# Cross-attention and routed FFN on one core: context loads reordered, value projections gathered at the start

## The chip, the core and the metric

The kernel runs on one core of one Trainium2 chip. The metric is the device time of one execution in microseconds (us), lower is better. The kernel before has a median of 1193.41 us in three runs (1193.36 to 1198.24). All trace times below count from the start of the profiled execution's span.

TensorE does the matrix products (PE in the profile, its weight loads PEld), VectorE is DVE, ScalarE is ACT, GpSimd is POOL, and SyncE (SP) issues most DMAs. ScalarE issues some DMAs too, in program order with its own work (ACTq).

## The reference, cut to what matters

```python
# x: (4, 1024, 256), context: (4, 77, 192), mask: (4, 77), 16 heads of 16 columns
def xattn(x, context, context_mask, Wq, Wk, Wv, Wo):
    q = (x @ Wq)            # per head
    k = (context @ Wk)
    v = (context @ Wv)
    scores = einsum('bhid,bhjd->bhij', q, k) * hd ** -0.5
    scores = where(context_mask, scores, -max)
    attn = softmax(scores)
    return einsum('bhij,bhjd->bhid', attn, v).reshape(B, N, DIM) @ Wo

x = x + xattn(layernorm(x), ctx_768, mask, Wq, Wk, Wv, Wo)
x = x + ffn(layernorm(x))   # a shared SwiGLU of width 1024 and 7 routed ones, top 2 of 7 per token
```

## The kernel before, in words

The 4096 tokens are 32 tiles of 128 rows, 8 tiles to a batch. **Phase A** is the attention, the first 250 us or so; after it come 16 shared FFN blocks of 256 tokens and then the routed ones. Phase A is a software pipeline written out by hand: every engine has its own function `step(s, has, tile)`, called for i = -2, -1, 0, 1, ... (VectorE and GpSimd start at -3), and `tile(o)` is i + o. In one step TensorE works on several tiles at once: `score` of tile i+1 (L523), `score_T` and `subtract_top` of tile i (L531, L538), `attend` of tile i-1 (L547), transposes of normalised rows (L566), of the row maxima (L633) and of outputs (L637), the `query` product of tile i+2 (L554), and the output product of tile i-2 (L660). Engines run their own instruction streams in order and meet at counting semaphores, so an instruction that waits holds up all that stands behind it on its engine.

**The start.** ScalarE issues five DMAs at L745 to L749: the mask broadcast to all partitions (`mask_s`), the key weights (`raw`), the context (`context`, a part of `routes`), the mask with keys on partitions (`mask_k`) and the value weights (`context` again). SyncE loads the first tiles of x and the constants at the same time. TensorE runs 12 products of zeros (`fill_time`, L497), waits for the key weights and context (`ld_keys`), and computes all keys (L504, four products of 308 columns). It then transposes the first normalised tile, computes its query (L554), and runs four more products of zeros before `score` of tile 0 and six after it. The products of zeros write a PSUM bank that nobody reads.

**Keys and masks on VectorE.** `key_masks` (L930 to L937) needs `mask_s`; `mean_keys`, `fill_keys` and `part_heads` (L951 to L967) need the key products, run for batch 0 first and for batches 1 to 3 in the steps of tiles 0, 1 and 2. `norm_stats` (L980, L983) gives the layer norm statistics, `qT` is copied at L1050, the four maxima of a tile are taken at L989, and L992 and L994 form `top`.

**Values.** The values of batch b are projected by TensorE at the end of the step with tile(1) = b (`project_values`, L510: two products of 256 columns, the contraction of 192 cut into 128 and 64). VectorE then lays them out for that batch (`lay_values`): one multiplication with the key mask (L974) and one copy of the mask as the column that makes the softmax sum (L976). `score_T` of tile b waits for that (`dv_vals`), because the values lie in PSUM bank 6, which `score_T` overwrites. So the first four steps of the pipeline each carry a projection on TensorE and a layout on VectorE. VectorE's step of tile 0 also holds `value_masks` (L941, L942) and `late_constants` (L918 to L922), which casts constants for the router that are first used at tile 8 and later.

Of the kernel before, what the change touches and what calls it, by code (L numbers as in the profile page):

```python
# [80 lines left out]
def program(nc, x, ctx_w, mask, mask_t, experts, consts, token_no, pads, out):  # L81
# [5 lines left out]
    with ExitStack() as stack:  # L87
# [124 lines left out]
        dv_vals, dv_minus, po_clear = (sem(n) for n in ("dv_vals", "dv_minus", "po_clear"))  # L212
        dv_masked = sem("dv_masked")
        ld_xa, ld_xr = sems("ld_xa", UNROLL), sems("ld_xr", 2)
# [274 lines left out]
        def _(pe):  # L489
# [18 lines left out]
            def project_values(b):  # L508
                for k, kp in ((0, P), (1, DC - P)):
                    last = mm(ps[0:M, S0 + 2, 0:D], ctx_s[0:kp, k, cut(b * M, M)], wv_s[0:kp, k, :],  # L510
                              start=k == 0, stop=k == 1)
                last.then_inc(pe_vals, 1)
# [56 lines left out]
            def step(s, has, tile, batch):  # L569
                if has(1):  # L570
                    pe.wait_ge(dv_qt, tile(1) + 1)
                    if tile(1) % (TILES // B) == 0:
                        pe.wait_ge(dv_keys, min(2, batch(1) + 1))
                    if has(-2):
                        pe.wait_ge(dv_norm, tile(-2) + 1)
                    if has(-3):
                        pe.wait_ge(dv_ont, tile(-3) + 1)
                    if has(0):
                        pe.wait_ge(ac_top, tile(0) + 1)
                    score(batch(1), (s + 1) % 2)  # L580
                    if tile(1) == 0:
                        fill_time(6)
                if has(0):
                    if tile(0) < B:
                        pe.wait_ge(dv_vals, tile(0) + 1)
                    if tile(0) == 0:
                        pe.wait_ge(dv_minus, 1)
                        pe.wait_ge(dv_masked, 2)
                    if has(-1):
                        pe.wait_ge(ac_exp, 4 * tile(-1) + 4)  # L590
                    if has(-3):
                        pe.wait_ge(dv_x1, tile(-3) + 1)
                    score_T(batch(0), s % 2)
                    pe.wait_ge(ac_top, tile(0) + 1)
                    subtract_top()
# [50 lines left out]
                if has(2):  # L646
                    pe.wait_ge(ac_rows, tile(2) + 1)
                    query()
                    if tile(2) == 0:
                        fill_time(4)  # L650
                if has(-2):
# [9 lines left out]
                    last.then_inc(pe_wo, 1)  # L661
                if has(1) and tile(1) < B:
                    if tile(1) == 0:
                        pe.wait_ge(ld_values, 16)
                    else:
                        pe.wait_ge(ac_exp, 4 * tile(0) + 3)
                    project_values(tile(1))

# [75 lines left out]
        def _(ac):  # L744
            ac.dma_start(mask_s[:], mask.rearrange("b k -> (b k)").unsqueeze(0).partition_broadcast(P)).then_inc(ld_mask, 16)  # L745
            ac.dma_start(raw[:, cut(0, 2 * D)], ctx_w[:, cut(2 * B * M, 2 * D)]).then_inc(ld_keys, 16)
            ac.dma_start(context[:, 0:2 * B * M], ctx_w[:, 0:2 * B * M]).then_inc(ld_keys, 16)
            ac.dma_start(mask_k[0:M, :], mask_t).then_inc(ld_mask_k, 16)
            ac.dma_start(context[:, 2 * B * M:], ctx_w[:, KEY_COLS:]).then_inc(ld_values, 16)  # L749
# [10 lines left out]
            def step(s, has, tile):  # L760
# [26 lines left out]
                if has(1):  # L787
                    ac.wait_ge(pe_top, tile(1) + 1)
                    copy(top_T, ps[:, G0 + 3, 0:P]).then_inc(ac_top, 1)
                if has(0):  # L790
                    soften(2, s % 2)
# [104 lines left out]
        def _(dv):  # L896
# [42 lines left out]
            def value_masks():  # L939
                dv.wait_ge(ld_mask_k, 16)  # L940
                link(V.tensor_copy(keep_k[0:M], mask_k[0:M]))  # L941
                link(V.tensor_tensor(keep_v[0:M], keep_k[0:M], none[0:M], ALU.max))  # L942

# [25 lines left out]

            def lay_values(b):  # L970
                if b == 0:
                    dv.wait_ge(po_clear, 1)
                dv.wait_ge(pe_vals, b + 1)
                V.tensor_scalar(vals[0:M, b, :, 0:HD], ps[0:M, S0 + 2, 0:D].rearrange("k (h c) -> k h c", h=H),  # L974
                                keep_v[0:M, b:b + 1], None, ALU.mult)
                V.tensor_copy(vals[0:M, b, :, HD], keep_v[0:M, b:b + 1].to_broadcast([M, H])).then_inc(dv_vals, 1)  # L976

# [18 lines left out]
            def step(s, has, tile):  # L996
# [8 lines left out]
                if has(1):  # L1005
                    maximum(tile(1) + 1)
                    if tile(1) == 0:
                        mean_keys(1, B - 1)
                        late_constants()
                    if tile(1) == 1:  # L1010
                        fill_keys(1, B - 1)
                    if tile(1) == 2:
                        part_heads(1, B - 1)
                if has(3):
                    n = tile(3) + 1
# [32 lines left out]
                if has(2):  # L1048
                    dv.wait_ge(pe_qp, tile(2) + 1)
                    V.tensor_copy(qT[:, s % 2, :], ps[:, G0 + 2, 0:D]).then_inc(dv_qt, 1)  # L1050
                if tile(1) == 0:
                    value_masks()
                if has(1) and tile(1) < B:
                    lay_values(tile(1))
                if has(-LX) and tile(-LX) >= GROUPED:
# [220 lines left out]
```

## Time and profile before

| | |
|---|---|
| median of three runs | 1193.41 us (1193.36 to 1198.24) |
| the profiled execution | 1193.05 us, of it 1191.3 us span |
| TensorE busy | 1151.4 us, 97% |
| VectorE, ScalarE, GpSimd busy | 589.4, 453.5, 360.0 us (49%, 38%, 30%) |
| phase A in the chain that ended last | to about 250 us |

The profiled execution is 0.36 us below the median. Its span leaves 1.75 us of its own time outside. A busy TensorE means that a product was in flight; products overlap, so the chain of work that ended last is the better view of what an extra product costs. In the chain each piece is what the next one waited for.

### The profile page before, as it was taken

The numbers are of one execution on the slowest core, as the hardware profiler recorded it, in microseconds if no ns is written. First come the engines' busy times: TensorE is split into PE (matmuls) and PEld (weight loads), VectorE is DVE, ScalarE is ACT, GpSimd is POOL, SyncE is SP. The second block draws the span as 40 slices with busy tenths as digits, with TensorE's granted clock in tenths as the row PEclk, the third lists the DMA queues.
The fourth block names the chain that finished last, engine by engine and source line by source line (L and its number), as shares of the span: only waits on it lengthen the run. The fifth ranks groups of instructions, "written<-read, shape, count | busy, mean of one in ns | idle before, by whom it ended". The sixth has DMA issues, their size and how long they took to land.

```text
span 1191.3 us, 30084 instructions
## 1 busy us (share of the span) xinstructions
PE 1151.4 (97%) x11646; PEld 1109.6 (93%) x11647; DVE 589.4 (49%) x1294; ACT 453.5 (38%) x810; POOL 360.0 (30%) x473
## 2 busy tenths in 40 slices
PE   7999999989999999999999999999999999999995
PEld 5788888789999999998999999999999999999995
DVE  5777777548334333353436454544345346334342
ACT  2576666545232322342324343323233225223221
POOL 1244444300777000022332322223323323323222
PEclk8999999989999999999999999999999999999998
DMA  3433332342521111114213242412114112112111
GB/s 106 161 108 102 103 108 87 108 175 73 117 45 36 53 53 40 39 41 138 35 31 101 63 128 33 128 31 35 31 22 141 27 26 35 27 26 35 26 27 18
DMA packets 66729, 81.00 MB, mean 68 GB/s; under 512 B 18136, under 2 KB 60632, under 8 KB 65624
## 3 DMA queue, kind: packets, MB, share of 16 engines
q1 hardware_dynamic: 48976, 41.13, 12.0%
q0 software_dynamic: 16160, 19.22, 10.2%
q10 hardware_dynamic: 1528, 19.75, 4.3%
q8 instruction: 45, 0.74, 0.3%
q14 instruction: 20, 0.16, 0.1%
HBM read 53.26 MB, written 27.03 MB: 67 GB/s over the span
## 4 chain that ended last, share of the span: by engine, by line
PE 89%; DMA 4%; issue 2%; DVE 2%; ACT 1%; POOL 1%; POOLq 0%; ACTq 0%; SPq 0%; DVEq 0%
PE ps L705 47%; PE ps L691 23%; PE ps L531 3%; PE ps L554 3%; PE ps L547 2%; PE ps L660 2%; PE ps L566 2%; PE ps L523 2%; DMA out_rows<-arena,rows_s 2%; PE ps L677 1%; PE ps L637 1%; DMA arena<-xT_d 1%; PE ps L538 1%; DMA routes<-in_ctx_w 1%; DVE w_lo L1125 1%
## 5 line engine op out<-in xcount | busy, mean ns | idle before, releaser
L705 PE MATMUL ps<-xT_hi,w_hi 128*128 128x256 f32 x1664 | 473.0, 284 | 4.2 <-DVE arena L1085 2.9
L705 PE MATMUL ps<-xT_lo,w_hi 128*128 128x256 f32 x1664 | 472.3, 284 | 0.0
L705 PE MATMUL ps<-xT_hi,w_lo 128*128 128x256 f32 x1664 | 472.1, 284 | 0.0
L821 ACT ACTIVATE arena<-ps 128x512 f32<-128x512 f32 x208 | 124.1, 597 | 534.9 <-PE ps L705 534.9
L705 PEld LDWEIGHTS ps<-xT_hi,w_hi 128*128 128x128 f32 x1664 | 320.7, 193 | 4.7 <-issue 2.2
L705 PEld LDWEIGHTS ps<-xT_lo,w_hi 128*128 128x128 f32 x1664 | 320.8, 193 | 0.1
L705 PEld LDWEIGHTS ps<-xT_hi,w_lo 128*128 128x128 f32 x1664 | 320.7, 193 | 0.0
L1085 DVE TENSOR_TENSOR arena<-arena,ps 128x512 f32<-128x512 f32 x208 | 142.8, 687 | 330.9 <-PE ps L705 327.4
L456 POOL DMA_INDIRECT out_rows<-arena,rows_s x74 | 119.4, 1613 | 432.7 <-DVE rows_s L1108 389.3
L691 PE MATMUL ps<-w_hi,hid_hi 128*128 128x256 f32 x832 | 239.3, 288 | 0.2 <-issue 0.2
L691 PE MATMUL ps<-w_lo,hid_hi 128*128 128x256 f32 x832 | 236.3, 284 | 0.0
L691 PE MATMUL ps<-w_hi,hid_lo 128*128 128x256 f32 x832 | 236.2, 284 | 0.0
L691 PEld LDWEIGHTS ps<-w_hi,hid_hi 128*128 128x128 f32 x832 | 160.3, 193 | 0.6 <-issue 0.6
L691 PEld LDWEIGHTS ps<-w_hi,hid_lo 128*128 128x128 f32 x832 | 160.3, 193 | 0.0
L691 PEld LDWEIGHTS ps<-w_lo,hid_hi 128*128 128x128 f32 x832 | 160.3, 193 | 0.0
L752 ACT ACTIVATE hid_hi<-arena 128x512 fp32r<-128x512 f32 x208 | 130.6, 628 | 59.4 <-DVE arena L1085 59.4
L1079 DVE TENSOR_TENSOR hid_lo<-arena,hid_hi 128x512 fp32r<-128x512 f32 x208 | 142.9, 687 | 5.2
L470 POOL DMA_INDIRECT arena<-xn_d,slots_g x72 | 75.8, 1053 | 174.2 <-DMA slots_g<-table_d 143.6
L446 POOL DMA_INDIRECT table_d<-pay,pos x64 | 66.6, 1040 | 73.1 <-DVE routes L1185 53.9
L1107 DVE TENSOR_SCALAR arena<-ps,slots_m 128x256 f32<-128x256 f32 x72 | 31.5, 479 | 110.6 <-PE ps L691 101.7
L989 DVE TENSOR_REDUCE smax<-ps 128x4 f32<-128x308 f32 x128 | 52.3, 471 | 9.6 <-PE ps L523 9.6
L405 POOL TENSOR_SCALAR mv<-mv 128x1 f32<-128x1 f32 x64 | 14.5, 226 | 124.6 <-DVE mv L983 124.6
(147 smaller groups left out, 1092.7 us busy)
## 6 DMA issues: line engine op xcount, KB each, us to landing
raw<-in_experts ACTq DMA_DIRECT2D x6, 3072.0 KB, 11.0
arena<-in_x SPq DMA_DIRECT2D x64, 128.0 KB, 2.5
raw<-in_experts SPq DMA_DIRECT2D x2, 3072.0 KB, 11.1
x_d<-x SPq DMA_DIRECT2D x32, 128.0 KB, 2.1
xn_d<-xn SPq DMA_DIRECT2D x32, 128.0 KB, 2.5
xT_d<-both_T SPq DMA_DIRECT2D x32, 128.0 KB, 2.2
arena<-xT_d SPq DMA_DIRECT2D x16, 256.0 KB, 2.9
arena<-x_d SPq DMA_DIRECT2D x16, 256.0 KB, 3.0
```

The source lines that it names most:

```text
L446: po.indirect_dma_start(out=table_d, out_offset=bass.IndirectOffsetOnAxis(ap=pos[:, k, t:t + 1], axis=0), in_=pay[:, k, t, :], in_offset=N ...
L456: po.indirect_dma_start(out=out, out_offset=bass.IndirectOffsetOnAxis(ap=rows_s[:, t:t + 1], axis=0), in_=y[:, t, :], in_offset=None, comp ...
L470: po.indirect_dma_start(out=xin[:, t, :], out_offset=None, in_=xn2_d, in_offset=bass.IndirectOffsetOnAxis(ap=slots_g[:, t, 0:1], axis=0)). ...
L531: mm(ps[0:M, S0 + j, cut(q * P, P)], keys[row_group(j), batch, q // 2, cut(q % 2 * M, M)], qT[row_group(j), slot, cut(q // 2 * P, P)], sta ...
L554: i = mm(ps[:, G0 + 2, cut(half * P, P)], wq_s[:, k, cut(half * P, P)], xnT[:, k, :], start=k == 0, stop=k == KT - 1)
L691: i = mm(ps[:, Y_BANK + t, 0:D], a[:, f, cut(t * P, P)], w[par][:, cut(o, D)], start=f == 0 and n == 0, stop=f == FT - 1 and n == 2)
L705: i = mm(ps[:, bank, cut(f * BLK, BLK)], w[par][:, cut(o, P)], a[:, k, :], start=k == 0 and n == 0, stop=k == KT - 1 and n == 2)
L752: return nc.scalar.activation(dst, src, ACT.Copy)
L821: nc.scalar.activation(gate[:, p % 2, :], ps[:, GATE + p % 2, :], ACT.Silu).then_inc(b_silu[p], 1)
L989: V.tensor_reduce(smax[:, j, :], ps[:, G0 + j, 0:4 * M].rearrange("p (q k) -> p q k", k=M), AX.X, ALU.max).then_inc(dv_max, 1)
L1079: V.tensor_tensor(hid_lo[:, pair, :], hid[:, pair, :], hid_hi[:, pair, :].bitcast(F32), ALU.subtract).then_inc(b_hlo[p], 1)
L1085: V.tensor_tensor(hid[:, cut(2 * p, 2), :].rearrange("p f n -> p (f n)"), gate[:, p % 2, :], ps[:, UP + p % 2, :], ALU.mult).then_inc(b_h[ ...
```

## The change

The change does five things:

1. ScalarE issues the key weights and the context first and the broadcast mask third.
2. `project_values` is called four times at the start: for batches 0 and 1 after the first `query`, in place of four products of zeros, and for batches 2 and 3 after `score` of tile 0, in place of six. The results of batches 0 and 1 go to bank 6, those of 2 and 3 to bank 7, two to a bank. The calls at the end of four steps are gone.
3. The multiplication with the mask goes from VectorE (one instruction in each of four steps) to ScalarE: four activations with a per-partition scale, in a row, after it has copied `top_T` of tile 0. `score_T` of tile 0 waits for all four (`ac_vals`).
4. The mask columns of all four batches are written by VectorE in one copy (`lay_sums`), together with `value_masks`, one step earlier.
5. `late_constants` moves from VectorE's step with tile(1) = 0 to the one with tile(1) = 3.

```diff
@@ -507,7 +507,7 @@
             def project_values(b):
                 for k, kp in ((0, P), (1, DC - P)):
-                    last = mm(ps[0:M, S0 + 2, 0:D], ctx_s[0:kp, k, cut(b * M, M)], wv_s[0:kp, k, :],
+                    last = mm(ps[0:M, S0 + 2 + b // 2, cut(b % 2 * D, D)], ctx_s[0:kp, k, cut(b * M, M)], wv_s[0:kp, k, :],
                               start=k == 0, stop=k == 1)
                 last.then_inc(pe_vals, 1)
@@ -579,10 +579,12 @@
                     score(batch(1), (s + 1) % 2)
                     if tile(1) == 0:
-                        fill_time(6)
+                        project_values(2)
+                        project_values(3)
                 if has(0):
-                    if tile(0) < B:
-                        pe.wait_ge(dv_vals, tile(0) + 1)
+                    if tile(0) == 0:
+                        pe.wait_ge(ac_vals, B)
+                        pe.wait_ge(dv_vals, 1)
                     if tile(0) == 0:
                         pe.wait_ge(dv_minus, 1)
                         pe.wait_ge(dv_masked, 2)
@@ -647,7 +649,9 @@
                     query()
                     if tile(2) == 0:
-                        fill_time(4)
+                        pe.wait_ge(ld_values, 16)
+                        project_values(0)
+                        project_values(1)
@@ -659,12 +663,6 @@
                     last.then_inc(pe_wo, 1)
-                if has(1) and tile(1) < B:
-                    if tile(1) == 0:
-                        pe.wait_ge(ld_values, 16)
-                    else:
-                        pe.wait_ge(ac_exp, 4 * tile(0) + 3)
-                    project_values(tile(1))
@@ -742,9 +740,9 @@
         @block.scalar
         def _(ac):
-            ac.dma_start(mask_s[:], mask.rearrange("b k -> (b k)").unsqueeze(0).partition_broadcast(P)).then_inc(ld_mask, 16)
             ac.dma_start(raw[:, cut(0, 2 * D)], ctx_w[:, cut(2 * B * M, 2 * D)]).then_inc(ld_keys, 16)
             ac.dma_start(context[:, 0:2 * B * M], ctx_w[:, 0:2 * B * M]).then_inc(ld_keys, 16)
+            ac.dma_start(mask_s[:], mask.rearrange("b k -> (b k)").unsqueeze(0).partition_broadcast(P)).then_inc(ld_mask, 16)
             ac.dma_start(mask_k[0:M, :], mask_t).then_inc(ld_mask_k, 16)
             ac.dma_start(context[:, 2 * B * M:], ctx_w[:, KEY_COLS:]).then_inc(ld_values, 16)
@@ -787,6 +785,13 @@
                     copy(top_T, ps[:, G0 + 3, 0:P]).then_inc(ac_top, 1)
+                    if tile(1) == 0:
+                        ac.wait_ge(po_clear, 1)
+                        ac.wait_ge(dv_keep, 1)
+                        for b in range(B):
+                            ac.wait_ge(pe_vals, b + 1)
+                            nc.scalar.activation(vals[0:M, b, :, 0:HD], ps[0:M, S0 + 2 + b // 2, cut(b % 2 * D, D)].rearrange("k (h c) -> k h c", h=H),
+                                                 ACT.Copy, scale=keep_v[0:M, b:b + 1]).then_inc(ac_vals, 1)
@@ -967,13 +972,11 @@
-            def lay_values(b):
-                if b == 0:
-                    dv.wait_ge(po_clear, 1)
-                dv.wait_ge(pe_vals, b + 1)
-                V.tensor_scalar(vals[0:M, b, :, 0:HD], ps[0:M, S0 + 2, 0:D].rearrange("k (h c) -> k h c", h=H),
-                                keep_v[0:M, b:b + 1], None, ALU.mult)
-                V.tensor_copy(vals[0:M, b, :, HD], keep_v[0:M, b:b + 1].to_broadcast([M, H])).then_inc(dv_vals, 1)
+            def lay_sums():
+
+                dv.wait_ge(po_clear, 1)
+                dv.wait_ge(dv_keep, 1)
+                V.tensor_copy(vals[0:M, :, :, HD], bc(keep_v[0:M], 2, H)).then_inc(dv_vals, 1)
@@ -1006,11 +1009,12 @@
                     maximum(tile(1) + 1)
                     if tile(1) == 0:
                         mean_keys(1, B - 1)
-                        late_constants()
                     if tile(1) == 1:
                         fill_keys(1, B - 1)
                     if tile(1) == 2:
                         part_heads(1, B - 1)
+                    if tile(1) == 3:
+                        late_constants()
@@ -1048,10 +1052,9 @@
-                if tile(1) == 0:
+                if tile(2) == 0:
                     value_masks()
-                if has(1) and tile(1) < B:
-                    lay_values(tile(1))
+                    lay_sums()
```

How instructions stand on the engines, in three places. First TensorE from the first query on (`att` is the tile of zeros, `routes` holds context and value weights; a row with [waits ...] names the semaphores ahead of it). Before:

```order
L554 MATMUL ps<-both_T,consts_s 128x128 x3
L497 MATMUL ps<-att 128x128 x4
L523 MATMUL ps<-keys,qT 128x154 [waits dv_keys,dv_qt]
L523 MATMUL ps<-keys,qT 128x154 x7
L497 MATMUL ps<-att 128x128 x6
L566 MATMUL ps<-consts_s,arena 128x128 [waits ac_xn,dv_max]
```

The same stretch of TensorE after the change:

```order
L554 MATMUL ps<-both_T,consts_s 128x128 x3
L510 MATMUL ps<-routes 77x256 [waits ld_values]
L510 MATMUL ps<-routes 77x256 x3
L523 MATMUL ps<-keys,qT 128x154 [waits dv_keys,dv_qt]
L523 MATMUL ps<-keys,qT 128x154 x7
L510 MATMUL ps<-routes 77x256 x4
L566 MATMUL ps<-consts_s,arena 128x128 [waits ac_xn,dv_max]
```

Eight products with values stand where ten products of zeros stood, four before `score` of tile 0 and four behind it.

Then TensorE in the step that scores tile 2, from its query's end to `score_T` of tile 1. Before:

```order
L554 MATMUL ps<-both_T,consts_s 128x128 x3
L510 MATMUL ps<-routes 77x256 [waits ac_exp]
L510 MATMUL ps<-routes 77x256
L523 MATMUL ps<-keys,qT 128x154 [waits ac_top,dv_qt]
L523 MATMUL ps<-keys,qT 128x154 x7
L531 MATMUL ps<-qT,keys 77x128 [waits ac_exp,dv_vals]
```

The same stretch after the change:

```order
L554 MATMUL ps<-both_T,consts_s 128x128 x3
L523 MATMUL ps<-keys,qT 128x154 [waits ac_top,dv_qt]
L523 MATMUL ps<-keys,qT 128x154 x7
L531 MATMUL ps<-qT,keys 77x128 [waits ac_exp]
L531 MATMUL ps<-qT,keys 77x128 x15
```

The projection between query and score is gone, and `score_T` no longer waits for VectorE's layout.

Last ScalarE after the change, from its first query copy to the first softening of tile 0:

```order
L750 ACTIVATE both_T<-ps 128x256 [waits pe_rows]
L750 ACTIVATE hid_lo<-ps 128x128 [waits pe_top]
L793 ACTIVATE vals<-ps,scratch 77x16x16 [waits pe_vals,dv_keep,po_clear]
L793 ACTIVATE vals<-ps,scratch 77x16x16 [waits pe_vals] x3
L753 ACTIVATE arena<-arena,mv 128x256 [waits pe_rows,po_dev1]
L756 ACTIVATE arena<-ps 77x512 [waits pe_st]
```

The four value copies stand behind `top_T` of tile 0 (`hid_lo`) and ahead of the normalisation of tile 2; before, nothing stood between these two.

## Rows read from the trace of the kernel before

**Rows 1.** The profile's page: busy time by engine, then the chain by engine

```profile
PE 1151.4 (97%) x11646; PEld 1109.6 (93%) x11647; DVE 589.4 (49%) x1294; ACT 453.5 (38%) x810; POOL 360.0 (30%) x473
...
PE 89%; DMA 4%; issue 2%; DVE 2%; ACT 1%; POOL 1%; POOLq 0%; ACTq 0%; SPq 0%; DVEq 0%
```

**Rows 2.** Chain that ended last, 0 to 60 us: start us, us, what

```profile
1.69 7.21 DMA routes<-in_ctx_w
...
8.94 5.37 PE ps L504 x8
...
15.40 2.07 PE ps L554 x8
17.47 1.70 PE ps L497 x8
19.17 0.78 PE ps L523 x16
...
23.48 0.06 DVE upper_s L918
...
23.92 0.34 DVE stat L980
...
25.85 1.11 PE ps L531 x32
...
29.83 1.02 PE ps L510 x4
30.85 0.74 PE ps L523 x16
...
36.18 1.01 PE ps L510 x4
37.20 0.74 PE ps L523 x16
...
43.38 1.03 PE ps L510 x4
...
45.47 1.07 PE ps L531 x29
```

**Rows 3.** Granted clock by stretch: us, PE, PEld, DVE, ACT, POOL, PEclk, DMA share, GB/s

```profile
8.80:14.30 5.50, 5.36 (x9) 2.06 (x9) 1.99 (x9) 0.00 (x0) 1.07 (x3) 0.50 0.47 173
...
17.40:19.10 1.70, 1.70 (x9) 1.49 (x7) 0.42 (x1) 0.00 (x0) 0.00 (x0) 0.52 0.02 5
19.10:19.90 0.80, 0.80 (x18) 0.64 (x17) 0.00 (x0) 0.00 (x0) 0.00 (x0) 1.00 0.00 0
...
249.56:254.50 4.94, 4.93 (x23) 4.94 (x24) 1.84 (x4) 4.23 (x7) 0.00 (x0) 0.50 0.91 328
```

**Rows 4.** Timeline of the start: start us, us, engine line op out<-in

```profile
0.75 0.42 ACTq L745 DMA_DIRECT2D mask_s<-in_mask  x1
...
8.29 0.55 DVE L930 CAST raw<-mask_s 128x308 f32<-128x308 uint8 x2
...
14.35 0.32 DVE L951 TENSOR_TENSOR raw<-ps,raw 128x154 f32<-128x154 f32 x1 [3.26 <-PE ps L504]
```

**Rows 5.** Timeline of the steps of tiles 0 to 3, same columns

```profile
15.24 0.59 ACT L755 ACTIVATE arena<-arena,mv 128x256 f32<-128x256 f32 x1
...
19.84 1.60 PE L497 MATMUL ps<-att 128*128 128x128 f32 x12
...
21.76 0.38 ACT L752 ACTIVATE both_T<-ps 128x256 f32<-128x256 f32 x1 [5.93 <-PE ps L566]
...
22.25 1.10 PE L554 MATMUL ps<-both_T,consts_s 128*128 128x128 f32 x8
22.45 0.28 ACT L752 ACTIVATE hid_lo<-ps 128x128 fp32r<-128x128 f32 x1 [0.31 <-PE ps L633]
...
23.20 1.18 PE L510 MATMUL ps<-routes 128*77 128x256 f32 x4
...
25.23 0.48 DVE L974 TENSOR_SCALAR vals<-ps,scratch 77x256 f32<-77x256 f32 x1
...
29.90 0.40 DVE L1050 COPY qT<-ps 128x256 f32<-128x256 f32 x1
...
44.33 0.81 PE L523 MATMUL ps<-keys,qT 32*128 32x154 f32 x16
```

More of the change, by code:

```diff
@@ L212, in program @@
         dv_vals, dv_minus, po_clear = (sem(n) for n in ("dv_vals", "dv_minus", "po_clear"))
-        dv_masked = sem("dv_masked")
+        dv_masked, dv_keep, ac_vals = sem("dv_masked"), sem("dv_keep"), sem("ac_vals")
         ld_xa, ld_xr = sems("ld_xa", UNROLL), sems("ld_xr", 2)
@@ L941, in value_masks @@
                 link(V.tensor_copy(keep_k[0:M], mask_k[0:M]))
-                link(V.tensor_tensor(keep_v[0:M], keep_k[0:M], none[0:M], ALU.max))
+                V.tensor_tensor(keep_v[0:M], keep_k[0:M], none[0:M], ALU.max).then_inc(dv_keep, 1)
             def by_batch(ap, b, n):
```

## The prediction, made before the change was run

> **What bounds the kernel now.** I read the page first: TensorE is busy 97% of the span, and 89% of the chain that ended last is TensorE [rows 1]. So what the change does to VectorE or ScalarE counts only where TensorE waits for them. The change touches nothing after the first fifty microseconds or so, and I read those next in the chain of waits. There the picture is different. Until 8.9 us the chain is the transfer of the context; then come the key products (5.37 us), the first query (2.07 us), the products of zeros (1.70 us) and the score of tile 0; from 19.97 to 25.85 us it runs through VectorE, and from then on mostly through TensorE again, with three projections of about 1.02 us each in it [rows 2]. Third I read the granted clock by stretch: it is half (1.2 GHz) from 8.80 us on and full (2.4 GHz) from about 19.03 us; the 0.52 of the stretch 17.40 to 19.10 is 0.07 us at full clock [rows 3]. Products issued before 19 us therefore cost about double: a query is 2.07 us there and 1.10 us later [rows 2, 5].
>
> **A. The key transfer is issued earlier.** The mask's DMA holds ScalarE's queue from 0.75 us for 0.42 us, and with the gap behind it the next starts at 1.21 [rows 4]. Key weights and context are thus issued 0.46 us earlier. The context lands 7.21 us after its issue [rows 2], far more than an issue takes, so bandwidth that SyncE's loads share has a part in it. The bounds are nothing (the shared engines set the landing) and 0.92 us (the mask's packets also get out of the way, as much again). I take 0.46 us.
>
> The Trainium skill (DMA: Bandwidth & Descriptors, Issuing engines are not separate DMA queues) says that all issuers' DMAs run on the same 16 engines and interleave. By that alone the order on one queue would bring little, and the sum would be 0.5 us worse. The trace before can't decide it.
>
> The mask lands later instead. VectorE first needs it at 8.29 us and, after the mask work and the statistics of tile 1, stands idle 3.26 us until 14.35 [rows 4]. That idle time hides up to 2.8 us of lateness (3.26 less the 0.46). I cost it at nothing.
>
> **B. Projections 0 and 1 instead of four zero products.** These lie on the path, ahead of score 0. At half clock the nearest row is the key products with the same cut of 128 and 64 rows: 5.37 us for four products of 308 columns [rows 2], which for four of 256 columns gives 5.37 x 256/308 = 4.46 us. At full clock four cost 2 x 1.02 = 2.04 us in the chain, 2 x 1.18 = 2.36 us by the timeline [rows 2, 5]. They start at 17.47 - 0.46 = 17.01 us. If the clock rises at 19.03 as before, 2.02 us pass at half clock and do 2.02/4.46 = 45% of the work; the other 55% takes 1.12 to 1.30 us, and score 0 starts at 20.2 to 20.3 instead of 19.17. If the rise comes 0.46 us earlier with the work ahead of it, 1.56/4.46 = 35% is done slowly, the rest takes 1.33 us, and score 0 starts at 19.9. I take 0.9 us later, A included.
>
> **C. Projections 2 and 3 instead of six zero products.** 2.04 to 2.36 us instead of 1.60 [rows 5]. They run beside VectorE's maxima and delay the next query by up to 0.8 us. That query ended at 23.35 [rows 5] and its reader, the copy of `qT`, came only after the statistics that start at 23.92 [rows 2]. With the late constants gone (D) about 0.7 us of cover remains, and I cost C at nothing. Its ends are 0 and 0.3 us.
>
> **D. VectorE's path to score 1.** `late_constants` stands in the chain from 23.48 to 23.92 [rows 2]: 0.38 us saved, allowing for the part of the next instruction's start that overlaps. In its new place, a step in which VectorE isn't in the chain, it is free. `score_T` of tile 0 started at 25.85 [rows 2], behind the layout on VectorE; it can now follow score 1 at once, which is worth a little under 0.1 us more. Together 0.45 us, if ScalarE is done. ScalarE's four copies stand behind `top_T`, which ended at 22.73 [rows 5], 23.3 with C's delay. The trace shows no such copy. The nearest rows are a PSUM copy of 128 x 256 without a scale operand, 0.38 us, and the normalisation with two operands, 0.59 us [rows 5]; four take 1.5 to 2.4 us and end at 24.8 to 25.7, against 25.4 when `score_T` wants to start. The form is nearer the first, so I take 0.40 us and they are hidden; the other end costs 0.3 us.
>
> The Trainium skill (ScalarE: Activation LUTs, Rules for kernel authors) advises VectorE, not ScalarE, for multiplications. The row of the replaced instruction is 0.48 us [rows 5], so an exchange of engines gains no busy time. By the rule the change would be about even here or lose; what counts in this trace is that VectorE is in the chain and ScalarE isn't.
>
> **E. The projections of the next steps go.** In the step of tile 2 the projection fills 29.83 to 30.85, but the `qT` copy runs 29.90 to 30.30 beside it [rows 2, 5], and score 2 must wait for that. So only some 0.45 of 1.02 us is saved. The step of tile 3 (36.18 to 37.20 [rows 2]) has the same form: 0.45 us again. In the next step the output product stands between query and projection, the `qT` copy is done by then, and the full 1.03 us at 43.38 goes. Behind it, score 4 ended at 44.33 + 0.81 = 45.14 and `score_T` came at 45.47 [rows 2, 5], because VectorE's layout delayed the residual addition: another 0.33 us. Sum of E: 0.45 + 0.45 + 1.03 + 0.33 = 2.26 us.
>
> **The sum.** +0.9 (A, B) - 0.45 (D) - 2.26 (E) = -1.8 us. It should be kept to the end, since TensorE hardly waits after this and the later stages are tied to it. Against the profiled execution's 1193.05 us this is 1191.2; that execution is 0.36 us below the median of 1193.41, so the median should come to about 1191.5 us. What one measurement of this kernel can tell from no change is about 0.5%, or 6 us; my gain lies well inside.
>
> **Rivals.**
>
> *The clock rises later (slower than before).* The products of zeros are also work that keeps TensorE without a gap. The 5.4 us of key products, nearly unbroken, did not raise the clock; the query and the zero products behind them did [rows 2, 3]. The projections have the key products' form. If they don't raise it either, projections 0 and 1 take 4.46 us and score 0 starts at 21.5; at half clock score 0 takes 1.5 us, projections 2 and 3 another 4.46, transposes, copy and query 3.1: `qT` 1 would be ready at 30.9 and score 1 start there, against 24.96 before (25.85 less the 0.9 of score 1). That is 5.9 us lost, less the 2.3 of E: +3.6 us, 1197.0. It decides against the change from about 3.6 us more of half clock on TensorE's path, since each costs half its length and the balance is 1.8. A rise midway gives 1194 to 1196.
>
> The Trainium skill (TensorE: Matmul & The Clock Gate, Why this matters for your kernels) asks for TensorE to be kept busy without gaps to reach full clock. The projections replace zeros by real work, and by that rule as it is put they should do as well as these; the row of the key products speaks for caution.
>
> *ScalarE or the mask is late.* Four copies at 0.6 us end 0.3 us late, C's end adds 0.3, and A brings nothing (0.46): -1.8 + 1.1 = -0.7 us, 1192.7. For it speaks that none of the three is seen in the trace.
>
> *The clock doesn't fall at 8.80.* It fell 0.14 us before the key products began at 8.94 [rows 2, 3]. If they begin 0.5 to 0.9 us earlier the fall may not happen. Key products at full clock take half, -2.7; the query -0.97; projections 0 and 1 2.04 us, 0.34 over the zeros they replace. With A: -0.46 - 2.7 - 0.97 + 0.34 = -3.8, with D and E -6.5 us, 1186.9. Against it: VectorE's mask work isn't done before some 11 us, which takes back up to 1 us, and the idle time of TensorE only shrinks.
>
> *The order of the change's effects holds, but the gain is given back later.* Near 250 us the clock is half for 4.94 us after a stretch of waiting [rows 3], which costs about 2.5 us. Work that arrives earlier may meet that fall differently, either way; I use it as 2.5 us of width, not as a case of its own.
>
> **Chances.** Forecast (1189.5 to 1192.5) 0.5; clock rises later (1193 to 1199) 0.25; ScalarE, mask or transfer late (1192 to 1193.5) 0.15; the clock stays up (1185 to 1189) 0.10. Two in ten left out gives 1187.0 to 1197.0: the upper end is the later clock in full, the lower one the clock that stays up. Faster by over 0.5% (below 1187.4) needs nearly all of the last case: 0.07. Slower by over 0.5% (above 1199.4) needs the late clock and more: 0.03. Same: 0.90.
>
> **What would show it.** The key products should start at about 8.5 us, and the granted clock turn full between 18.5 and 19.1. Score 0 should start at about 20 us, score 1 5.4 us after it, and scores 2 and 3 without a projection ahead of them, 5.4 and 5.9 us later. `score_T` of tile 0 should be released by score 1, not by ScalarE; the four copies should be near 0.40 us each. No projection should stand in the chain after 25 us, and VectorE's idle time before its first key instruction should be over 1 us. I am wrong if half clock is seen past 19.1 us, if ScalarE releases `score_T`, or if the later stages take a different time.

## The result

The changed kernel has a median of 1183.15 us in five runs (1181.56 to 1189.42), the kernel before 1193.52 us in the runs beside it. The ratio is 0.9921, 95% interval 0.9903 to 0.9938: 0.8% faster, where I had forecast 0.15%, and outside my range of 1187.0 to 1197.0. The profiled execution took 1182.61 us against 1193.05, and its span is 10.6 us shorter.

The chain that ended last in the changed kernel, 0 to 60 us (start us, us, what), answers to [rows 2]:

```profile
1.21 4.47 DMA routes<-in_ctx_w
...
5.72 2.93 PE ps L504 x8
8.65 0.38 PE ps L566 x2
...
9.49 1.16 PE ps L554 x8
10.65 2.21 PE ps L510 x8
12.86 0.74 PE ps L523 x16
13.60 2.34 PE ps L510 x8
...
23.84 0.81 PE ps L523 x16
...
29.58 0.81 PE ps L523 x16
...
35.67 0.74 PE ps L523 x16
36.41 1.01 PE ps L531 x29
```

The context now lands 4.47 us after its issue, not 7.21, and the key products begin at 5.72 us. They take 2.93 us instead of 5.37, the query 1.16 instead of 2.07: both run at full clock. Score 0 starts at 12.86 us instead of 19.17, and `score_T` of tile 3 at 36.41 instead of 45.47.

The timeline of the changed kernel shows when data reached VectorE and what ScalarE's copies cost; it answers to [rows 4, 5]:

```profile
7.35 0.55 DVE L935 CAST raw<-mask_s 128x308 f32<-128x308 uint8 x2 [1.05 <-DMA mask_s<-in_mask]
...
10.06 0.29 DVE L956 TENSOR_TENSOR raw<-ps,raw 128x154 f32<-128x154 f32 x1
...
16.63 0.27 ACT L750 ACTIVATE hid_lo<-ps 128x128 fp32r<-128x128 f32 x1
16.78 1.55 ACT L793 ACTIVATE vals<-ps,scratch 77x256 f32<-77x256 f32 x4
...
17.98 0.42 DVE L1054 COPY qT<-ps 128x256 f32<-128x256 f32 x1
...
19.09 1.05 PE L531 MATMUL ps<-qT,keys 32*77 32x128 f32 x32
```

The mask is now the last thing that VectorE waits for, 1.05 us, and its work holds the first key instruction back to 10.06 us, 1.4 us after the key products end. TensorE doesn't feel it here only because projections 0 and 1 fill the time: the `qT` copy ends at 12.55 us, 0.3 us before score 0. The four copies take 1.55 us together and end at 18.33, before score 1 is even running; `score_T` of tile 0 is not held by them.

Stretches of the start, TensorE only (us, busy (x), PEclk, DMA share, GB/s). First the kernel before, then the changed one:

```profile
2.00:4.00 2.00, 2.00 (x12) 1.00 0.53 116
...
5.00:7.00 2.00, 1.15 (x9) 1.00 0.89 328
```

```profile
2.00:4.00 2.00, 2.00 (x12) 1.00 0.91 301
...
5.00:7.00 2.00, 1.84 (x10) 1.00 0.42 101
7.00:8.00 1.00, 1.00 (x4) 1.00 0.73 253
```

Before, the transfers ran at 116 GB/s from 2 to 4 us, after the change at 301. The slow stretch has not gone: it is at 5 to 7 us now, 101 GB/s, when the mask has its turn. What moved is who stands behind it. The other queue feels the slow stretch too: the x of tile 0, which SyncE issues at 0.75 us in both, reaches VectorE at 5.17 us before and at 3.81 after.

```profile
5.17 0.43 DVE L980 BATCH_NORM_STATS2 stat<-arena 128x6 f32<-128x256 f32 x1 [3.83 <-DMA arena<-in_x]
```

```profile
3.81 0.43 DVE L983 BATCH_NORM_STATS2 stat<-arena 128x6 f32<-128x256 f32 x1 [2.48 <-DMA arena<-in_x]
```

The savings by stage, each a difference between two starts in the two profiles:

| stage | forecast | measured |
|---|---|---|
| start of the key products (8.94 to 5.72) | -0.46 | -3.22 |
| key products (5.37 to 2.93) | 0 | -2.44 |
| end of the keys to end of the query (3.16 to 2.00) | 0 | -1.16 |
| projections 0 and 1 instead of four zero products (1.70 to 2.21) | +1.36 | +0.51 |
| score 0 to `score_T` of tile 0 (6.68 to 6.23) | -0.45 | -0.45 |
| from there to `score_T` of tile 3 (19.62 to 17.32) | -2.26 | -2.30 |
| sum to `score_T` of tile 3 | -1.8 | -9.06 |
| to the first down product (257.76 to 249.22 in the chain) | 0 | +0.52 |
| shared blocks, to the first routed transpose (518.89 to 508.75) | 0 | -1.60 |
| the rest of the span | 0 | -0.46 |

The fourth forecast, +1.36, is the +0.9 of A and B without A's -0.46. The stages behind `score_T` of tile 3 come to -1.54 us: the shared blocks hold a wait that only the kernel before has, told of below.

### The profile page after: what moved, and what is told of

The parts are those of the page before. It is cut to its first block, busy times and chain, and to the rows that moved or that the text cites. A ratio compares the mean times of both kernels' runs of the same rounds, so it can differ in the third digit from the quotient of the medians.

```text
span 1180.7 us, 30040 instructions
## 1 busy us (share of the span) xinstructions
PE 1145.4 (97%) x11626; PEld 1105.9 (94%) x11627; DVE 587.0 (50%) x1287; ACT 455.4 (39%) x814; POOL 360.7 (31%) x473
## 4 chain that ended last, share of the span: by engine, by line
PE 94%; DMA 1%; issue 1%; DVE 1%; ACT 1%; POOLq 0%; POOL 0%; DVEq 0%; ACTq 0%
PE ps L703 50%; PE ps L689 25%; PE ps L554 3%; PE ps L531 3%; PE ps L547 2%; PE ps L664 2%; PE ps L566 2%; PE ps L523 2%; PE ps L675 1%; PE ps L639 1%; PE ps L538 1%; DMA out_rows<-arena,rows_s 1%; PE ps L510 0%; DMA routes<-in_ctx_w 0%; DVE w_lo L1128 0%
## 6 DMA issues: line engine op xcount, KB each, us to landing
raw<-in_experts SPq DMA_DIRECT2D x2, 3072.0 KB, 10.4
```

## The experiments

The theories: the broadcast mask at the head of the queue holds back all transfers; TensorE's clock at the key products hangs on when they come and on what TensorE did before; the gathered projections are worth the 2.7 us of the forecast's C to E and no more. The rivals: the issue order is worth only its issue time, and the gain belongs to the gathered projections.

**Only the order of the DMAs (kernel before).**

```diff
-ac.dma_start(mask_s[:], mask...)       # first
 ac.dma_start(raw[:, cut(0, 2 * D)], ...)
 ac.dma_start(context[:, 0:2 * B * M], ...)
+ac.dma_start(mask_s[:], mask...)       # third
```

> The kernel before with one edit: the broadcast mask is issued third on ScalarE's queue, behind key weights and context. Theory 1 (the mask's transfer, small rows read from one place, holds back whatever is queued with it): the key products start at 5.5 to 6.5 us instead of 8.94, the granted clock is full during them (they take 2.9 us instead of 5.4), the score of tile 0 starts near 12.5 to 13 us and the time falls by 6 us, to about 1187. Rival (the earlier landing belongs to the whole change or to the run, and the issue order is worth only its 0.46 us of issue): key products at 8.0 to 8.5 us, half clock, time within 1 us of before.

Measured: 1187.5 us (1185.8 to 1188.74), ratio 0.9952 (0.9938 to 0.9966). Moving one line brings 6.0 of the 10.4 us. Its chain, 0 to 60 us:

```profile
1.69 5.55 DMA mask_s<-in_mask
...
12.59 0.85 PE ps L523 x16
...
38.94 1.06 PE ps L531 x29
```

Score 0 starts at 12.59, as early as in the changed kernel, and `score_T` of tile 3 26.35 us later, as it was before (26.30). So the start is the DMA order's and the 2.75 us after score 0 are the projections'. The mask line of this chain says more: it leads over VectorE's mask and key work to score 0, and TensorE waits for that.

```profile
12.59 0.81 PE L523 MATMUL ps<-keys,qT 32*128 32x154 f32 x16 [0.82 <-DVE qT L1050]
```

The later mask thus isn't free with the early keys. In the changed kernel the projections stand in this gap of 0.82 us, so score 0 starts only 0.27 us later there, behind key products that began 0.23 us earlier. The span of this run is 4.1 us longer than the changed kernel's: 2.5 us up to `score_T` of tile 3, of which 1.7 are left at the first down product, 1.4 in the shared blocks, which hold the wait here too (1.2 us), and 0.9 behind them.

**Only the projections and the layout (changed kernel, mask first).**

```diff
+ac.dma_start(mask_s[:], mask...)       # first again
 ac.dma_start(raw[:, cut(0, 2 * D)], ...)
 ac.dma_start(context[:, 0:2 * B * M], ...)
-ac.dma_start(mask_s[:], mask...)
```

> The changed kernel with the mask's DMA put back to the front of ScalarE's queue; projections and layout stay gathered at the start. Theory 1: the key products start near 8.9 us at half clock, so the transfer and clock part of the gain (some 6 us) is lost and about 1 to 2.5 us stays: 1190 to 1192.5. This is also the case that the prediction summed for its terms B to E. Rival: the key products still start before 7 us, time 1183.

Measured: 1192.25 us (1188.33 to 1204.86 in 12 runs), ratio 1.0000 (0.9976 to 1.0023). The median is in the expected band, but the comparison finds no gain. The profiled run, 1198.37 us, is one of the four longest of the 12, which spread over 16 us. Its chain:

```profile
8.96 4.75 PE ps L504 x8
...
16.87 4.04 PE ps L510 x8
20.92 1.34 PE ps L523 x16
22.25 4.25 PE ps L510 x8
...
30.20 1.41 PE ps L523 x16
```

and its granted clock by stretch (all engines, then PEclk, DMA share, GB/s):

```profile
20.00:26.00 6.00, 6.00 (x26) 2.47 (x25) 3.51 (x10) 0.00 (x0) 0.00 (x0) 0.50 0.00 0
26.00:32.00 6.00, 5.22 (x41) 4.09 (x43) 1.19 (x4) 2.48 (x7) 1.05 (x3) 0.50 0.17 46
```

The clock is half until after 30 us, though TensorE is busy without a gap from 20 to 26. This is the forecast's first rival, with score 1 at 30.20 where it had said 30.9. It is one profile; that the other long runs have the same cause is likely but not shown. For it speaks a run further down, the same kernel with 24 products of zeros, where keys, query and projections take full-clock times and none of 10 runs is above 1192.58 us.

**The mask from 128 copies of the row (kernel before, mask first).**

```diff
-ac.dma_start(mask_s[:], mask...unsqueeze(0).partition_broadcast(P))
+ac.dma_start(mask_s[:], mask_rows)      # (128, 308) in DRAM, equal rows
```

> The kernel before, mask still first, but its source in DRAM holds 128 separate copies of the row (same 128 packets of 308 bytes, at different addresses). Theory 1a (reading one address 128 times is what is slow): everything behind it lands early, key products at 6 to 6.5 us, full clock, time about 1187. Theory 1b (128 small packets are slow wherever they are read, or the position alone counts): key products at 8.5 to 9 us as before, time 1193.

Measured: 1187.63 us (1186.38 to 1188.87), ratio 0.9949 (0.9932 to 0.9966). The same 128 packets of 308 bytes, still in front, cost nothing. The issue rows of this kernel, then of the kernel before (out<-in, queue, count, KB, us from issue to landing):

```profile
mask_s<-in_mask_rows ACTq DMA_DIRECT2D x1, 38.5 KB, 2.5
```

```profile
mask_s<-in_mask ACTq DMA_DIRECT2D x1, 38.5 KB, 5.4
```

and this kernel's chain and its stretch from 2 to 4 us:

```profile
1.25 5.44 PE ps L497 x24
6.68 2.69 PE ps L504 x8
```

```profile
2.00:4.00 2.00, 2.00 (x12) 1.00 0.97 262
```

So neither the place at the head nor the size and number of the packets is the cause, but that all of them read the same 308 bytes. The key products now wait for the products of zeros, not for data.

**More products of zeros (kernel before).**

```diff
-fill_time(12)
+fill_time(24)
```

> The kernel before with 24 products of zeros at the start instead of 12, which keeps TensorE at work until the key products. Theory (the clock falls at 8.8 us because TensorE stands idle from 6.15 us on): the granted clock stays full, key products take 2.9 instead of 5.4 us from the same start at 8.9, the score of tile 0 starts near 15 us instead of 19.17, the time falls by some 4 us to 1189. Rival (the fall has to do with the operands or the transfer): half clock from about 8.8 us on, time 1193.

Measured: 1186.08 us (1184.37 to 1186.83), ratio 0.9935 (0.9917 to 0.9952). The mechanism is as expected: the context lands as late as before, and the keys run at full clock.

```profile
8.94 2.93 PE ps L504 x8
...
12.71 1.16 PE ps L554 x8
13.87 0.89 PE ps L497 x8
14.76 0.78 PE ps L523 x16
```

Score 0 is 4.41 us earlier, near the 4.2 expected. The medians differ by 7.4 us, the profiled spans by 6.3: the 4.41, 1.6 us in the shared blocks, where the wait of the kernel before (more below) is absent, and 0.3 elsewhere. The other 1.1 us, between medians and profiles, is not placed.

**Fewer products of zeros (changed kernel).**

```diff
-fill_time(12)
+fill_time(3)
```

> The changed kernel with 3 products of zeros at the start instead of 12: TensorE stands idle from about 2.5 us to the key products at 5.7. Theory (the clock at the key products is set by what TensorE did before them): half clock from the key products on, 5.4 us instead of 2.9 for them, and the projections, which have the same form, leave it at half clock for long, as in the run with the mask first; time 1190 to 1198 with a wide spread. Rival (the earlier transfer alone decides, the idle time is short enough): full clock, key products 2.9 us, time 1183.

Measured: 1188.02 us (1185.85 to 1198.29 in 10 runs), 4.9 us above the changed kernel's median. TensorE stands idle for 3.10 us before the keys, and the keys take 5.37 us again:

```profile
1.24 1.65 PE L497 MATMUL ps<-att 128*128 128x128 f32 x6 [1.24 <-DVE att L912]
6.00 5.37 PE L504 MATMUL ps<-routes,raw 128*128 128x308 f32 x8 [3.10 <-DMA routes<-in_ctx_w]
...
14.33 3.03 PE L510 MATMUL ps<-routes 128*77 128x256 f32 x8
```

The clock rose during projections 0 and 1 here (3.03 us lies between 2.4 and 4.3), earlier than I had expected of this run: with these products running it can rise too.

**Late transfer, clock held up, projections gathered (changed kernel, mask first, 24 products of zeros).**

> The changed kernel with the mask put back to the front and 24 products of zeros at the start: late transfer, projections gathered, clock held up. Theory (transfer and clock are separate terms, and the projections' gain of 2.7 us is independent of both): key products start at 8.9 us and take 2.9, score of tile 0 near 16 us, score_T of tile 3 near 39.6 us, time 3.2 us above the changed kernel, 1186, and narrow spread. Rival (the wide spread with the mask first, 1188 to 1205, comes from the transfer or from the values landing late, not from the clock): wide spread again and a median of 1190 or more.

Measured: 1191.03 us (1185.92 to 1192.58 in 10 runs), ratio 0.9969 (0.9957 to 0.9981). The start is as expected, keys at 9.02 us for 2.93, score 0 at 16.13, `score_T` of tile 3 at 39.68. The time isn't, and the median is the one that the expectation gave its rival, 1190 or more. But the profile places the loss elsewhere than the rival did: 4.4 us against the changed kernel lie in the shared blocks. TensorE's waits of this kernel, 230 to 520 us (in total, times, longest), and its clock:

```profile
PE ps L703 <- DVE xT_lo L1067: 2.7, 1, 2.7
```

```profile
314.00:316.00 2.00, 1.57 (x10) 0.82 0.01 1
316.00:318.00 2.00, 2.00 (x12) 0.50 0.92 165
```

The transposed block that TensorE waits for was 16.38 us in transfer, and the wait was followed by a stretch of half clock. The kernel before has the same wait in a smaller size and without the half clock behind it, and the changed kernel none:

```profile
PE ps L705 <- DVE xT_lo L1064: 1.4, 1, 1.4
```

**The second expert's weights loaded two blocks later,** in that kernel and in the changed one with `mask_rows`:

```diff
-load_raw(2)
-with ac.Fori(ROUTE_AT, NBLK) as g:
-    act_block(ac.snap(g, min_val=ROUTE_AT, max_val=NBLK - 1))
+for g in (ROUTE_AT, ROUTE_AT + 1):
+    act_block(g)
+load_raw(2)
+with ac.Fori(ROUTE_AT + 2, NBLK) as g:
+    act_block(ac.snap(g, min_val=ROUTE_AT + 2, max_val=NBLK - 1))
```

> The changed kernel with the mask first and 24 products of zeros, and in addition the load of the second expert's weights (3 MB) issued two FFN blocks later. Without that edit this kernel ran at a median of 1191.0 where its first 40 us said 1186: TensorE waited 2.7 us for a transposed block that was 16 us in transfer while the weights and GpSimd's table writes were in flight, and the clock fell after it. Theory (the weights' load is what it collides with): no such wait, the shared blocks take 259.7 us, time 1186 with a spread of under 3 us. Rival (the table writes alone hold it back): the wait stays, 1191.

> The changed kernel with the mask read from 128 copies of the row and the second expert's load issued two blocks later. If both the theories on the start and on the collision hold, this is the fastest form: 1181 to 1182.5 with no run above 1184, where the changed kernel had runs of 1185.2 and 1189.4. Rival (the collision is no part of the changed kernel's spread): the same as without the later load, 1182.5.

Measured: 1190.8 us (1186.68 to 1194.48) and 1187.17 us (1183.14 to 1189.58). The wait is in both, 2.4 and 2.7 us, and the second kernel is slower than without the edit (1182.45 us, below). My expectation of no wait falls. But the wait did not stay where it was: it moved with the load. The slow transfer of the kernel above, then that of the second kernel here:

```profile
296.62 16.38 DMA arena<-xT_d
```

```profile
328.12 16.22 DMA arena<-xT_d
```

At the old place the second kernel's transfer, issued at 293.38 us, keeps ScalarE waiting, but lands early enough that TensorE doesn't wait:

```profile
306.54 0.63 ACT L750 ACTIVATE xT_hi<-arena 128x512 fp32r<-128x512 f32 x1 [2.32 <-DMA arena<-xT_d]
```

GpSimd's table writes run at both places (291 to 375 us). In these two profiles they alone cause no wait, and with the load beside them there is one. So the load has a part in it. What it does without table writes was not run, and it isn't the whole cause: the changed kernel has both together, a transfer of 11.8 us and no wait.

**The mask rows in the changed kernel, with 12 and with 10 products of zeros.**

> The changed kernel with the mask still third on ScalarE's queue, but read from 128 separate copies of the row in DRAM. Theory 1a (the slow part is that one address is read by all): the stretch of low transfer rate from 5 to 8 us goes, the mask lands before 6 us instead of at 7.3 and its work on VectorE ends near 8.5 us instead of 9.3; the key products are ahead of it anyway and start at 5.7, so the time moves by less than 1 us: 1182 to 1183.5. If the key products' start or the statistics of tile 1 were still held by the mask, it would fall by 1 to 2 us.

> The changed kernel with the mask read from 128 copies of the row and 10 products of zeros at the start instead of 12. In the profiled run of the form with 12 the zeros ended at 6.49 us, after the key data had landed, so the key products waited for the zeros. Theory: with 10 they end at 5.6 at the latest, the key products start when their data lands, 5.6 to 5.8 us, 0 to 0.8 us earlier, and the clock stays full: 1181.5 to 1182.5. Rival (two products less let the clock fall): key products 5.4 us long, 1187.

Measured: 1182.45 us (1181.49 to 1183.04) and 1183.69 us (1182.07 to 1185.82), ratios 0.9909 (0.9892 to 0.9926) and 0.9916 (0.9896 to 0.9937). Neither can be told from the changed kernel, though both beat the kernel before. Read from separate rows the mask makes a shallower dip when it is third in the queue, 201 GB/s where it was 101:

```profile
5.00:7.00 2.00, 2.00 (x12) 1.00 0.85 201
```

It lands 4.9 us after its issue there, against 5.6 from one row. With 12 products of zeros the keys began at 6.49 us because the zeros ended there, with 10 at 5.57 us, at full clock. The 0.9 us at the start did not show in the time, and the profiles show a place where it went: with 10, TensorE's clock fell to half from about 227 to 230 us behind a wait of 1.57 us, and with 12 it did not fall behind the same wait of 1.56 us.

**The layout on VectorE (changed kernel).** The four activations leave ScalarE, and four multiplications stand in VectorE's stream behind the `qT` copy of tile 1:

```diff
+if tile(1) == 0:
+    for b in range(B):
+        dv.wait_ge(pe_vals, b + 1)
+        V.tensor_scalar(vals[0:M, b, :, 0:HD], ps[...], keep_v[0:M, b:b + 1], None, ALU.mult).then_inc(ac_vals, 1)
```

> The changed kernel with the four multiplications of the layout on VectorE, behind the copy of qT of tile 1, instead of on ScalarE. Theory (VectorE is on the path there, ScalarE isn't): four times 0.48 us with overlaps, 1.6 us, run from 18.4 to 20.0 us beside the score, score_T of tile 0 starts at 20.1 instead of 19.1 and the maxima of tile 1 at 20.0 instead of 19.3; 0.7 to 1.0 us slower, 1184. Rival (the engine of the layout doesn't matter once it is out of the later steps): time equal within 0.3 us.

Measured: 1185.13 us (1182.99 to 1185.56), ratio 0.9924 (0.9905 to 0.9943): 2.0 us over the changed kernel's median, but the intervals overlap, so it is the trace that decides. The key products began 1.0 us later in this profile, as the zeros took longer, and that is no part of the edit.

```profile
19.11 1.65 DVE L1051 TENSOR_SCALAR vals<-ps,scratch 77x256 f32<-77x256 f32 x4
...
20.81 1.11 PE L531 MATMUL ps<-qT,keys 32*77 32x128 f32 x32 [0.75 <-DVE vals L1051]
```

TensorE waits 0.75 us for VectorE here; the place decides, not the speed (1.65 us on VectorE, 1.55 on ScalarE).

**Late constants back in the step of tile 0 (changed kernel).**

> The changed kernel with late_constants back in VectorE's step of tile 0. Theory: VectorE's path from the maxima of tile 0 to qT of tile 1 grows by its 0.38 us, but in the changed kernel that qT copy waited for nothing in between only because the query ends at 17.94 and the statistics at 17.93, so the whole 0.3 to 0.4 us is seen at score 1: 6.0 us after score 0 instead of 5.6; time 0.4 us more, which the timing can hardly tell. Rival: hidden behind projections 2 and 3, score 1 at 5.6 us after score 0.

Measured: 1183.21 us (1182.33 to 1187.06), score 1 at 18.78, which is 5.78 us after score 0 instead of 5.60. The move is worth about 0.2 us and not the 0.38 of the instructions moved. With the late constants in place the chain to score 1 leads over VectorE; without them it leads over projections 2 and 3 and the query, so these take the rest.

**Both kernels profiled once more.**

> The kernel before, unchanged, profiled once more. In its first profile TensorE waited 1.4 us at about 316 us for a transposed block that was 15 us in transfer. Theory (that wait is chance and no part of the change): it may be there or not, or of another size, and the first 60 us are as in the first profile within 0.5 us up to the rise of the clock. Rival (it belongs to the old order of work): 1.4 us again at the same place.

> The changed kernel, unchanged, profiled once more. In its first profile there was no such wait, and the key products began at 5.72 us as the zeros had just ended. Theory of chance: a wait of 0 to 3 us for the transposed block may show, and the products of zeros end between 5.5 and 6.8 us by when the clock rises. Rival: no wait again, and the key products at 5.7 us.

Measured: 1195.65 and 1184.65 us, one run each. The kernel before waits 1.6 us for the transposed block this time, the changed one not at all, as in the first profiles. The first stretch varies: in the kernel before the clock rose after score 0 (1.39 us long instead of 0.78), and in the changed one the zeros ended later, at 6.7 us:

```profile
1.25 5.49 PE ps L497 x24
6.74 3.00 PE ps L504 x8
```

Of the profiles with the load at its old place, the kernel before and its variants have the wait in four of five (not with 24 products of zeros), the changed kernel and its variants in one of nine (mask first with 24 products of zeros). That speaks against pure chance. Why it is there in some kernels stays open.

## Why the prediction was wrong

**A failed, in size by a factor of seven.** I bounded the earlier transfer at 0.92 us, the mask's issue time twice over. The last bound should have been the slow stretch itself: [rows 2] gave 7.21 us for the context, and the stretch from 2 to 4 us ran at 116 GB/s while other stretches of the same trace ran at over 400. I said bandwidth was shared and did not ask why it was low there, and no row stood behind the bound of 0.92. The broadcast mask takes 5.4 us to land for 38.5 KB, equal rows at 128 addresses 2.5, and while it is read both queues are slow. Measured, A is 3.22 us. The rule of the Trainium skill that I weighed (DMA: Bandwidth & Descriptors, Issuing engines are not separate DMA queues) did not settle the order's worth, and the 0.5 us worse that I drew from it was wrong: the queues do share, as the later x of SyncE's queue shows, and so one slow transfer at the head costs the other queue as well.

A's other half, the later mask costed at nothing, was wrong as well: with early keys VectorE's mask work holds score 0 back by 0.82 us when nothing else stands there. The projections hid it, which my sum didn't have.

**The clock was the wrong case.** I had it as a rival with a chance of 0.10: keys at full clock, 1186.9 us. The clock at full for the keys is what happened, and the price was near: from the end of transfer to score 0 the forecast rival saved 3.3 us, the trace 3.1 (2.44 + 1.16 - 0.51). Its condition, keys 0.5 to 0.9 us earlier, was met by far because A was so wrong. The products of zeros end at 5.57 us in this profile and the keys begin at 5.72, so the idle time of 2.8 us that preceded the low clock is 0.15. The runs with 24 and with 3 products of zeros show that cause alone, in both directions. The time, 1183.15 us, lies below this rival's range too (1185 to 1189), because A was 2.8 us larger than in its sum and the shared blocks gave 1.6 more.

**B's price** was right for its case: at half clock four projection products took 4.04 to 4.25 us (I had 4.46), at full clock 2.19 to 2.34 (I had 2.04 to 2.36).

**C to E were right in the sum and partly by luck:** -2.71 forecast, -2.75 measured. The table's cut at `score_T` of tile 0 flatters the parts, since that product is no longer on the way to score 2. From score 0 to score 1 the change saved 0.19 us, where D with C at nothing had 0.45; from score 1 (24.96 and 18.46 us) to `score_T` of tile 3 it saved 2.56, where E had 2.26. ScalarE's copies were 0.39 us each in a row against my 0.40, and hidden. The late constants are worth 0.2, not 0.38, because C was not free: projections 2 and 3 put off the query's end from 4.18 to 5.08 us after score 0, 0.9 us later, where the cover was about 0.7.

Of the signs I had named, those up to score 0 failed (key products at 8.5 us, score 0 at 20), and those behind it held: scores 1 to 3 follow at 5.60, 5.38 and 5.74 us, for 5.4, 5.4 and 5.9 expected.

**"Kept to the end" held to about 0.5 us in phase A,** the 0.52 lost there being mostly the half clock near 250 us that I had named: the 48 products that begin in it take 8.58 us in the changed kernel and 8.19 before. But another 1.6 us came in the shared blocks, from a wait that I had not looked at: in the kernel before TensorE waits 1.4 us at 316 us, in the waits of the profile as plainly as the rest.

**The first rival is real.** With the mask first and the projections gathered, the profiled run is at half clock from 9.6 us, in the key products, to past 30 us, and the kernel shows no gain. The Trainium skill (TensorE: Matmul & The Clock Gate, Why this matters for your kernels) asks for unbroken work; in that run TensorE was busy without a gap from 20 to 26 us at half clock. The trace's busy time does not tell how dense the work is.

## What to carry to other kernels

Look at the transfer rate of the first microseconds, not only at when data lands: here a broadcast read of one short row slowed both queues for some 2 us. Everything on the start path should be issued ahead of it or be read from separate rows. What stands between the products that keep the clock up and the first real ones is worth more than its own length, since at half clock the products that follow took nearly double (5.37 us for 2.93). Where two terms hang together, as an earlier transfer and the clock, price them as one case.

## What was not expected of the hardware

- 128 reads of the same 308 bytes land in 5.4 us, and the rate of all transfers is 116 GB/s meanwhile; from 128 addresses they land in 2.5 us and the rate is 262 GB/s. Both are with the mask first in its queue; third, they land in 5.6 and 4.9 us.
- A granted clock of 1.00 at the start is no evidence: in the run with 3 products of zeros the stretch 5.90 to 11.40 reads 1.00, and the key products in it take 5.37 us, as at 0.50 in [rows 3]. Durations tell the clock there.
- The same 12 products of zeros took 4.33 us in one profile of the changed kernel and 5.49 in the other, which moved the key products from 5.72 to 6.74 us.
- The low clock lasted to after 30 us under the projections' products in one run, and rose within 3 us of them in another.
